# Four graph layers on eight cores: VectorE operands moved to PSUM, the last pair's scores in plain fp32, two pairs' first products plain

### What does this kernel compute?

```
L0: Xp = x Wp + bp (8 heads of 32); Xc = Xp C^T; relu(tanh(A * (Xc Xp^T)) Xp)
L1: two hypergraph convolutions (256 -> 512 -> 256) with relu and a layer norm between
L2: e = leaky_relu(sj + si + ab); T = row-normalised A * exp(e);
    relu(x Wk0 + T x Wk1 + T T x Wk2 + biases)
L3: xg = x * sigmoid(deg * Wd + bd); QK = sigmoid(xg Wqk^T + bqk)
    scores = (QK QK^T / 16) * A;  attn = scores / rowsum
    relu((attn xg) Wl^T + bl + xg Wr^T)
```

### What was edited?

Four things change together. VectorE's operands: `shift` becomes a product reduction over three neighbouring numbers (mean, rstd, -1); `hop2_read`, `mix_read`, the exponent's argument and the exponent itself are written back into their PSUM banks instead of SBUF, and `sj` and the node degrees are read from PSUM. The last pair: scores, z and the mix product stay fp32, with the Gram product and the scores cut per graph, and `qk` + 1 is done on VectorE. `PLAIN_XP` and `PLAIN_XC` go from 1 to 2. `PLAN` and `BANK` are new throughout, as is the list of warm-up products (24 before, 15 after).

```diff
-    "hop2": "hop2_read",
+    "hop2": "res2",
+    "end_gram_0": "",
+    "end_gram_1": "",
-    "y0_0": "y0_read_0",
-    "y0_1": "y0_read_1",
+    "y0_0": "sj",
+    "y0_1": "sj",
-    "mix_0": "mix_read_0",
+    "mix_0": "res3_1",
-    "si": "e_pre",
+    "si": "alpha",
-    "prop": "prop_read",
+    "prop": "node_r",
+EMPTIED_LAST = {"rz_0": "rz_read_0", "rz_1": "rz_read_1"}
-PLAIN_XP, PLAIN_XC = 1, 1
+PLAIN_XP, PLAIN_XC = 2, 2
...
-                prop[p][:, 0:G * (P + 1)].rearrange(...)[:, :, P:P + 1]
+                ps("prop", p)[:, 0:G * (P + 1)].rearrange(...)[:, :, P:P + 1]
...
             def shift_of(k, n, p):
-                dve.scalar_tensor_tensor(out=shift[k][:, :], in0=mean_var[k][:, :, 0], scalar=-1.0,
-                                         in1=rstd[k][:, :], op0=ALU.mult, op1=ALU.mult) \
-                    .then_inc(sem(f"shift{k}"), 1)
+                dve.tensor_reduce(shift[k][:, :], norm[:, k, :, 0:6:2], AX.X, ALU.mult).then_inc(sem(f"shift{k}"), 1)
...
             def e_pre_step(n, p):
-                    last = act.activation(e_arg[:, g, :], ps("si", p)[:, g * P:(g + 1) * P], ACT.Prelu,
-                                          bias=sj[:, g:g + 1], alpha=0.2)
+                    e_arg = ps("si", p)[:, g * P:(g + 1) * P]
+                    last = act.activation(e_arg, e_arg, ACT.Prelu, bias=sj[:, g:g + 1], alpha=0.2)
             def e_exp_step(n, p):
-                act.activation(e_exp[:, :, :], e_arg[:, :, :], ACT.Exp).then_inc(sem("e_exp"), 1)
+                e_arg = ps("si", p)[:, 0:G * P]
+                act.activation(e_arg, e_arg, ACT.Exp).then_inc(sem("e_exp"), 1)
...
             def alpha_step(n, p):
-                dve.tensor_tensor(alpha[:, :, :], e_exp[:, :, :], adjT[p][:, :, :], ALU.mult) \
+                dve.tensor_tensor(alpha[:, :, :], ps("si", p)[:, 0:G * P].rearrange("p (g n) -> p g n", g=G),
+                                  adjT[p][:, :, :], ALU.mult) \
...
             def hop2_read_step(n, p):
-                    last = dve.scalar_tensor_tensor(out=res[2][:, g, :], in0=ps("hop2", p)[:, g * D:(g + 1) * D],
-                                                    scalar=row_r[:, at:at + 1], in1=y0[:, g, 0:D],
+                    hop2 = ps("hop2", p)[:, g * D:(g + 1) * D]
+                    last = dve.scalar_tensor_tensor(out=hop2, in0=hop2, scalar=row_r[:, g:g + 1], in1=y0[:, g, 0:D],
                                                     op0=ALU.mult, op1=ALU.add)
             def res2_step(n, p):
-                dve.scalar_tensor_tensor(out=res[2][:, :, :], in0=res[2][:, :, :], scalar=0.0, in1=x2[p % 2][:, :, :],
+                dve.scalar_tensor_tensor(out=res[2][:, :, :], in0=ps("hop2", p).rearrange("p (g d) -> p g d", g=G),
+                                         scalar=0.0, in1=x2[p % 2][:, :, :],
                                          op0=ALU.max, op1=ALU.add).then_inc(sem("res2"), 1)
...
             def mix_read_0_step(n, p):
-                    dve.scalar_tensor_tensor(out=mix[:, g, :], in0=ps(f"mix_{g}", p)[:, 0:D],
+                    dve.scalar_tensor_tensor(out=ps("mix_0", p)[:, g * D:(g + 1) * D], in0=ps(f"mix_{g}", p)[:, 0:D],
...
             def sj_step(n, p):
-                dve.tensor_scalar(sj[:, :], y0[:, :, D], e_const[:, 0:1], None, ALU.add).then_inc(sem("sj"), 1)
+                for g in range(G):
+                    last = dve.tensor_scalar(sj[:, g:g + 1], ps(f"y0_{g}", p)[:, D:D + 1], e_const[:, 0:1], None, ALU.add)
+                last.then_inc(sem("sj"), 1)
...
+            def once_end_qk_step(n, p):
+                wait(dve, "qk_tanh", PAIRS)
+                dve.tensor_scalar(qk[:, :, :, :], qk[:, :, :, :], 1.0, None, ALU.add).then_inc(sem("qk"), 1)
+            def end_scores_of(g):
+                dve.wait_ge(sem("gram"), p + g + 1)
+                dve.scalar_tensor_tensor(out=scores[:, g, :], in0=ps(f"end_gram_{g}", 0)[:, 0:P], scalar=1.0 / 64,
+                                         in1=adjT[p][:, g, :], op0=ALU.mult, op1=ALU.mult).then_inc(sem("scores"), 1)
...
             def mix_of(g, n, p):
+                if n == PAIRS:
+                    pe.wait_ge(sem("scores"), p + g + 1)
+                    claim(f"mix_{g}", n, (f"z3_hi_{g}", n))
+                    pe.matmul(ps(f"mix_{g}", p)[:, 0:D + 1], scores[:, g, :], z3_end[:, g, :],
+                              start=True, stop=True).then_inc(sem(f"mix_{g}"), 1)
+                    return
...
+            def end_gram_of(g):
+                for c in range(NC):
+                    last = pe.matmul(ps(f"end_gram_{g}", 0)[:, 0:P], qk[:, c, g, :], qk[:, c, g, :],
+                                     start=c == 0, stop=c == NC - 1)
+                last.then_inc(sem("gram"), 1)
```

More of the change, by code:

```diff
@@ L86 @@
     "once_ident0": [66],
-    "xt_loaded": [70, 280, 1032, 1423, 2055, 2856, 3943, 7078],
+    "xt_loaded": [70, 238, 864, 1566, 2131, 2761, 5035, 5748],
     "once_v_0": [112],
     "once_w_0": [154],
-    "once_w_c": [196],
-    "adj_loaded": [238, 322, 732, 948, 1647, 1689, 4069, 4111],
+    "adj_loaded": [196, 280, 948, 990, 1692, 1776, 2845, 7595],
+    "once_w_c": [322],
     "once_w_1": [364],
-    "once_w_2": [406],
     "once_bp": [412],
-    "once_wp_hi": [558],
-    "xp": [587, 1452, 2134, 3248, 4546, 8257, 11025, 13510],
@@ L97 @@
[L97 to L114, removed]
[7 rows of a table removed]
@@ L138 @@
[L138 to L147, removed]
@@ L199 @@
-    "once_wqk_hi": [5608],
-    "once_hbqk": [5755],
[5 rows of a table removed]
-    "e_pre": [6178, 7617, 10539, 13105, 15691, 17881, 20013, 20977],
-    "once_wqk_lo": [6219],
-    "y12_read_0": [6232, 7671, 10688, 13447, 14846, 17264, 20114, 21078],
-    "y12_1": [6276, 7665, 10486, 13371, 15958, 17936, 19958, 20974],
-    "e_exp": [6331, 7773, 10748, 13173, 15840, 17990, 20081, 21045],
-    "alpha": [6378, 7905, 10795, 13816, 16010, 18038, 20161, 21092],
[6 rows of a table removed]
-    "deg": [6791, 6824, 10182, 11878, 14585, 15709, 20194, 20481],
@@ L243 @@
-    "z3_lo_0": [9612, 12334, 16260, 17837, 20018, 21470, 22518, 23163],
-    "gram": [9620, 12007, 14915, 17184, 19151, 21113, 22292, 22952],
-    "scores": [9822, 12099, 15252, 17572, 19413, 21206, 22485, 23045],
-    "s_hi": [10217, 12145, 15298, 17664, 19653, 21312, 22531, 23090],
-    "s_lo": [10309, 12666, 16533, 18134, 19703, 21406, 22600, 23163],
[11 rows of a table removed]
[L259 to L262, removed]
@@ L263 @@
-    "once_end_x_0": [23770],
-    "once_end_rstd_1": [23786],
-    "once_end_store_0": [23805],
-    "once_end_x_1": [23878],
-    "once_end_store_1": [23912],
+    "once_bp_read": [540],
+    "xp": [587, 1390, 2279, 3298, 4552, 7897, 9837, 13069],
+    "inc": [646, 1104, 1837, 3028, 5519, 7408, 9682, 12733],
+    "edge_w": [646, 1083, 2028, 3086, 6194, 9124, 10873, 16010],
+    "edge_n": [677, 1136, 2174, 3201, 5551, 7661, 9714, 14391],
+    "edge_0": [726, 1184, 2282, 4214, 5600, 7758, 10978, 14475],
@@ new lines @@
+    "edge_1": [751, 1210, 2458, 4240, 5889, 8318, 11015, 14927],
+    "inc_b": [770, 1228, 2476, 4815, 6135, 8336, 11342, 15270],
+    "prop": [861, 1563, 2953, 4965, 6578, 9298, 12438, 16262],
+    "xp_read": [865, 1886, 3136, 4571, 6002, 8369, 10754, 13854],
+    "adjN_loaded": [906, 1074, 5790, 5832, 7140, 7553, 14586, 14670],
+    "xpT_turned": [960, 2015, 3255, 4693, 6098, 8592, 10908, 14636],
+    "xpT_read": [1007, 2062, 3437, 5159, 6857, 9739, 11521, 14822],
+    "x0_loaded": [1032, 2089, 3365, 4993, 7637, 8749, 11026, 14628],
@@ new lines @@
+    "prop_read": [1056, 2457, 3535, 5133, 6907, 9347, 12828, 16375],
+    "once_wp_hi": [1092],
+    "deg_inv_0": [1097, 3021, 4120, 5910, 7401, 9924, 14384, 16441],
+    "xcT": [1099, 2193, 3465, 5010, 6507, 9767, 11760, 15145],
+    "once_w_2": [1116],
+    "xcT_read": [1189, 2408, 3562, 5084, 6665, 9841, 11835, 15246],
+    "scores0_0": [1280, 2509, 3677, 5265, 7328, 10065, 12482, 15391],
+    "scores0_1": [1346, 2575, 3743, 5331, 7394, 10131, 12548, 15457],
+    "xT0_hi": [1360, 2561, 3751, 4167, 6933, 10410],
@@ new lines @@
+    "mask_0": [1394, 2634, 3791, 5400, 7451, 10179, 12600, 15506],
+    "once_w1_hi": [1411],
+    "xT0_lo": [1430, 2630, 4090, 5618, 7777, 12310],
+    "mask_1": [1453, 2693, 4001, 5460, 7542, 10238, 12660, 15566],
+    "once_c_hi": [1505],
+    "mask_2": [1513, 2752, 4060, 5583, 7601, 10298, 12753, 15794],
+    "tanh_0": [1535, 2765, 4073, 5532, 7650, 10316, 12733, 15864],
+    "once_w1_lo": [1554],
+    "mask_3": [1572, 2812, 4127, 5643, 7811, 10363, 12812, 15854],
+    "once_sums": [1608],
@@ new lines @@
+    "once_v_1": [1608],
+    "once_gamma_h": [1630],
+    "deg_inv_1": [1631, 3195, 4224, 5977, 8573, 10357, 14727, 16890],
+    "tanh_1": [1644, 2883, 4219, 5714, 7883, 10462, 12990, 16135],
+    "once_w_3": [1650],
+    "once_v_3": [1734],
+    "once_sums_read": [1739],
+    "once_wp_lo": [1777],
+    "headsT": [1781, 3021, 4407, 5857, 8125, 10624, 13300, 16307],
+    "once_spread": [1882],
```

(203 more changed lines are left out.)

49 lines of the change are left out of this document (removed), and 181 rows, old and new, of tables (BANK, PLAN).

### What does the profiler show before the change?

One profiled execution on the slowest core, in us unless ns is written; L12 is line 12 of the kernel. 1 busy time (PEld: TensorE's weight loads), 2 busy tenths in 40 slices (PEclk: granted clock), 3 DMA queues, 4 the chain that ended last, 5 costly groups with the idle time before them and its releaser, 6 DMA issues. The chain is left out here.

```text
span 259.0 us, 5460 instructions; the slowest of 8 cores (256.7 to 259.0 us)
## 1 busy us (share of the span) xinstructions
PE 239.6 (93%) x1890; PEld 205.7 (79%) x1890; DVE 215.4 (83%) x576; ACT 154.6 (60%) x323; POOL 120.2 (46%) x173
## 2 busy tenths in 40 slices
PE   6998899999999999999999999999979999989960
PEld 4677688899799889878978899879858898866850
DVE  0478989988999899997989987899996897987565
ACT  2284787485856966377556646766462657565550
POOL 1026355437508275450744262056672465782542
PEclk9999799999999999999999999999988999999996
DMA  5995310821003002000010010020100000101012
GB/s 134 296 274 169 84 43 4 239 48 59 4 23 82 0 0 63 1 20 4 13 51 0 3 41 24 0 65 0 41 3 0 32 11 3 41 1 43 1 41 81
DMA packets 10029, 13.20 MB, mean 51 GB/s; under 512 B 785, under 2 KB 8082, under 8 KB 9746
## 3 DMA queue, kind: packets, MB, share of 16 engines
q1 hardware_dynamic: 10002, 12.86, 17.1%
HBM read 10.76 MB, written 2.10 MB: 50 GB/s over the span
## 5 line engine op out<-in xcount | busy, mean ns | idle before, releaser
L598 POOL TENSOR_TENSOR var_eps<-mean_var,eps 128x2 f32<-128x2 f32 x31 | 7.3, 236 | 60.3 <-DVE mean_var L1122 60.2
L785 ACT ACTIVATE x<-res,shift,rstd 128x256 f32<-128x256 f32 x32 | 17.4, 594 | 15.4 <-DVE shift L1140 15.4
L1646 PE MATMUL psum<-wk_hi,xT_hi 128*128 128x258 f32 (+1 forms) x64 | 24.4, 381 | 0.5 <-DVE wts L1185 0.5
L602 POOL TENSOR_TENSOR rstd<-var_eps,minus_half 128x2 f32<-128x2 f32 x31 | 21.7, 698 | 2.4
L1646 PE MATMUL psum<-wk_lo,xT_hi 128*128 128x258 f32 (+1 forms) x64 | 22.1, 345 | 0.0
L1646 PE MATMUL psum<-wk_hi,xT_lo 128*128 128x258 f32 (+1 forms) x64 | 22.0, 343 | 0.0
L1140 DVE SCALAR_TENSOR_TENSOR shift<-mean_var,rstd 128x2 f32<-128x2 f32 x31 | 15.6, 505 | 7.0 <-POOL rstd L602 6.8
L1132 DVE TENSOR_TENSOR att<-psum,adjT 128x512 f32<-128x512 f32 x32 | 20.6, 679 | 0.4 <-PE psum L1713 0.3
L1646 PE MATMUL psum<-w_hi,zT_hi 128*128 128x256 f32 x64 | 19.0, 297 | 0.1
L1646 PE MATMUL psum<-w_hi,zT_lo 128*128 128x256 f32 x64 | 18.0, 282 | 0.0
L1646 PE MATMUL psum<-w_lo,zT_hi 128*128 128x256 f32 x64 | 18.0, 281 | 0.0
(11 more groups left out here) (210 smaller groups left out, 838.6 us busy)
## 6 DMA issues: line engine op xcount, KB each, us to landing
xt_in<-in_xt SPq DMA_DIRECT2D x8, 256.0 KB, 3.1
x<-in_x SPq DMA_DIRECT2D x8, 256.0 KB, 3.7
out<-wts SPq DMA_DIRECT2D x7, 256.0 KB, 2.2
vec<-in_v SPq DMA_DIRECT2D x3, 384.0 KB, 4.4
wts<-in_w SPq DMA_DIRECT2D x1, 1028.0 KB, 9.1
wts<-in_w SPq DMA_DIRECT2D x1, 1027.5 KB, 12.1
adjT<-in_adj_t SPq DMA_DIRECT2D x8, 128.0 KB, 5.9
adjN<-in_adj SPq DMA_DIRECT2D x8, 128.0 KB, 2.6
```

The costliest lines, as they stand in the source:

```text
L598: pool.tensor_tensor(var_eps[k][:, :], mean_var[k][:, :, 1], (eps4 if k == 1 else eps)[:, :], ALU.add) \
L602: pool.tensor_tensor(rstd[k][:, :], var_eps[k][:, :], minus_half[:, :], ALU.pow) \
L785: act.activation(dst[:, g, :], res[k][:, g, :], ACT.Identity, scale=rstd[k][:, g:g + 1], bias=shift[k][:, g:g + 1]).then_inc(sem(f"x{k + 1 ...
L1646: last = pe.matmul(dst, a, r, start=b == 0 and j == 0, stop=b == len(lhs) - 1 and j == 2)
```

### How fast was the old version?

| | |
|---|---|
| median of 3 runs | 260.57 us (260.52 to 260.64) |
| profiled execution, its own time | 260.77 us |
| its span, slowest core (1) | 259.0 us |
| spans of the cores | 256.7 to 259.0 us |
| TensorE busy | 239.6 us (93%), 1890 instructions |
| VectorE busy | 215.4 us (83%), 576 |
| ScalarE busy | 154.6 us (60%), 323 |
| GpSimd busy | 120.2 us (46%), 173 |
| L1140, shift, VectorE, 128x2 | x31, 15.6 us, mean 505 ns |

### What was expected?

The prediction took TensorE to bound the kernel, busy for 37.62 of 40 us in the middle. From 260.6 us it took 2.1 us for the end and 1.0 us for the middle: 257.5 us, range 255.3 to 259.9.

### Faster or slower?

The kernel now needs 5.7% less time.

| | before | after |
|---|---|---|
| median | 260.61 us (260.52 to 260.85, 4 runs) | 245.84 us (245.51 to 246.22, 4 runs) |
| ratio, after to before | | 0.9433 (95% interval 0.9416 to 0.945) |
| spans of the cores in the profiled run | 256.7 to 259.0 us | 241.5 to 244.4 us |
| TensorE busy | 239.6 us | 232.4 us |
| VectorE busy | 215.4 us | 199.4 us |

What follows compares the result with a forecast made beforehand.

Steps and rivals of the forecast that it cites:

- VectorE would shed about 10 us through shift, 0.3 us for each layer norm: In the middle, shift as a reduction takes some 0.3 us off every layer norm's chain, some 10 us off VectorE.
- TensorE hides nearly all of it; 1.0 us is credited: In the middle, TensorE's work covers VectorE's saving; of 2.4 us idle there and its like elsewhere, 1.0 us is gained.
- The end gives 2.1 us, more than any other part, as GpSimd's bias addition becomes the bound: At the end, unsplit scores and z let it start 1.7 us earlier, bound by GpSimd's addition; a further 0.4 us makes 2.1.
- The further 0.4 us for the previous pair's normalisation: At the end, the previous pair's normalisation being out of VectorE's way should give a further 0.4 us.
- The second pair's plain products cost TensorE 1.2 us and give it back: net zero: In the fill, plain products add 0.4 and 0.8 us on TensorE; splits removed and idle time make the net zero.
- New waits from banks held longer might eat the gain: Waits of 0.4 us in each of 8 pairs, 3.2 us, plus 1.2 us of plain products: 261.9 us; slower, chance 0.07.

### Why was the prediction wrong in its size and right in its direction?

The main cause of the 14.8 us: VectorE operations that read two operands from SBUF stood still until GpSimd's current operation had ended, and these waits went through VectorE's fixed list to TensorE. With the operand part alone undone in the changed kernel, all else kept, the time was 259.8 us, 14.0 us above the changed kernel's 245.84; VectorE was then busy 214.9 us instead of 199.4. With shift alone undone, one instruction form and nothing else, it was 254.05 us, 8.2 us above, for 9.0 us more of busy VectorE. In both kernels a shift that doesn't meet a large GpSimd operation takes some 150 ns, so the form itself costs nothing, and the wait is shown as the cause of these 8.2 us. The Trainium skill's page "SBUF — State Buffer" (section "Who interferes with whom") says that VectorE and GpSimd share a port pair that is locked for a whole instruction, that a VectorE instruction with two SBUF inputs needs it, and that whoever comes second blocks fully. The traces agree for VectorE behind GpSimd's large operations, with shift ending 0.02 us behind them; they do not for GpSimd's power of two numbers, which takes 0.69 us and under which 24 shifts of the kernel before took 151 ns.

Some 2 us of the 14.8 are the clock that followed the waits. In the kernel before, six of eight cores fell to 1.2 GHz for 3.4 us in the fill, just after TensorE had stood for 2 us behind a shift of 2.3 us. Of 19 runs of it, the two in which every core's mean clock was 0.989 or more took 258.79 and 258.95 us, the others 260.30 to 261.38. With the operand part undone, the two of ten runs without such a core took 257.66 and 257.87 us, 12 us above the changed kernel and not 14. That the wait set off the fall is likely, not shown: two cores waited as long and did not fall, and with only the last pair's scores split, which leaves the changed kernel's fill as it was, one core of eight fell too.

- *VectorE would shed about 10 us through shift, 0.3 us for each layer norm.* Right: 11.0 us, 355 ns each. VectorE was busy 16 us less in all; sj, node_r, alpha, res2 and res3 had not been counted.
- *TensorE hides nearly all of it; 1.0 us is credited.* This is the step that failed: the overlap of VectorE's waits with TensorE's work. The operand part measured 14.0 us in place of 1.0, and shift alone 8.2. Busy shares had led to it: TensorE was busy for 37.62 of 40 us, so it seemed that only 2.4 us were to be had. But VectorE was busy for 34.02 us of the same stretch, in a fixed order, with most of its work on the way of some pair to TensorE. A delay on such a full engine is handed on. With the same list of TensorE in both programs, undoing the operand part made TensorE 12.4 us later at its last product, mostly in jumps of 0.3 to 1.2 us, and it never caught up by more than 0.15 us. Also, the busy time of TensorE is no floor: on two cores that kept their clock until the end it was 235.7 us with the operand part undone and 232.4 us without, for the same 1,873 products. The ends of products are modelled, so part of a stall can count as busy; so some 3 us of the waiting stood in the "busy" column, where the prediction didn't look.
- *The sign was there before the change.* The chain of the kernel before that ended last has two operations on two numbers that take over 1 us each (core 1):

```profile
187.80 1.10 DVE sj L1373
...
190.34 1.23 DVE node_r L1234
```

The mean of 505 ns of shift, for a form that takes 152 ns alone, with one of its 31 instances on each layer norm's chain, was the number to follow to TensorE. Its longest instance, 2.31 us in the fill, is what TensorE's longest wait there, 1.97 us, goes back to.
- *The end gives 2.1 us, more than any other part, as GpSimd's bias addition becomes the bound.* The bound was right, and the size nearly: with the last pair's scores split again the changed kernel took 247.57 us, 1.7 us more, and the addition released the first denominator in the trace. It was not the part that gives most: the operands gave eight times as much. The last pair's stretch from `xg_lo` to the end fell by 3.1 us, from 18.0 to 14.9; half of it came with the new order, which the prediction had not counted. The further 0.4 us for the previous pair's normalisation was not measured by itself.
- *The second pair's plain products cost TensorE 1.2 us and give it back: net zero.* Too low: with them split again, at places chosen by hand, the kernel took 247.68 us, 1.8 us more. The plain C product took 1.10 us as said, but the splits had sat on the path in the fill, with TensorE waiting 1.1 us for the low part of C and 0.9 us for that of x.
- *New waits from banks held longer might eat the gain.* They didn't: TensorE had no idle time in the windows from 80 to 200 us. The new order by itself was no gain either: with everything else undone it took 262.36 us, against 260.69 us for the kernel before, measured beside it. But the operands are worth more in it: in the old order shift and hop2 together gave 5.9 us, for 10.9 us less of busy VectorE, and in the new one shift alone 8.2 us for 9.0.

The single parts add up to 14.0 + 1.7 + 1.8 = 17.5 us, less the 1.7 us of the new order: 15.8 us, against 14.8 measured. The parts overlap: with the operands already undone, undoing the other two cost 2.6 us (259.8 to 262.36) and not 3.5. Single medians are not better than some 1 us either (the run with the operand part undone ranged over 3.7 us). Open is how the 5.8 us of the operand part beside shift are shared among its members, and how much of them is the wait for GpSimd rather than the buffers and their waits that came back with the SBUF operands; and whether the last pair's and the second pair's parts would gain as much in another order.

### What carries over to other kernels?

Compare the mean of each small VectorE operation with its shortest instance: where it is several times longer and ends just as a GpSimd operation ends, it is waiting. One operand in PSUM, or here a reduction over a single SBUF tensor, took the wait away. Do not price such a wait by the idle time of the fullest engine: with two engines that are both some 85% busy or more in the middle, and fixed lists, half to nearly all of it was passed on (5.9 us for 10.9 us of VectorE in the old order, 14.0 us for 15.5 us in the new one). To see what a part is worth, run two programs with the same list on the bounding engine and subtract the starts.
